# Vision tower with routed experts on one core: residual updates moved in the drain of the attention layers, and the experts' first product moved by one step

### What is the reference?

```python
def _L1_attn_ref(hidden, ...):
    x = hidden
    x = x + global_latent_attn(rmsnorm(x, norm1_w), g_wq, g_kv_down, g_k_up, g_v_up, g_wo)
    x = x + local_gqa_attn(rmsnorm(x, norm2_w), l_wq, l_wk, l_wv, l_wo)
    return x

def _L1_ffn_ref(x, prototypes, B, A, bias, temp):
    xf = x.reshape(-1, IN_DIM)
    ...
    dists = jnp.sqrt(jnp.maximum(d2, 0.0))
    w = jax.nn.softmax(-dists / t, axis=1)
    topw, topi = jax.lax.top_k(w, 2)
    topw = topw / jnp.sum(topw, axis=1, keepdims=True)
    for tslot in range(2):
        idx = topi[:, tslot]
        wt = topw[:, tslot:tslot + 1]
        h = jnp.einsum('nri,ni->nr', B[idx], xf)
        y = jnp.einsum('nor,nr->no', A[idx], h) + bias[idx]
        out = out + wt * y
    return out.reshape(*lead, OUT_DIM)

h = h + _L1_attn_ref(_layernorm(h), ...)
h = h + _L1_ffn_ref(_layernorm(h), ...)
```

### What was edited?

There are two parts. On PE, first_maps runs with a lag of four steps where it was five, at the same place in the step. On DVE, in the drain of the layers from step total + 3 on, the residual of tile t - 7 is computed at the end of step t, behind the division of tile t - 6, where it was computed at the start of step t + 1; step total + 3 does both that of tile t - 8 and that of tile t - 7.

```diff
@@ -835,8 +835,8 @@
                 turn_x(t - 2, s)
             if has(5):
                 turn_shares(t - 5, 1 - s)
-            if has(5):
-                first_maps(t - 5, (r + 3) % 4)
+            if has(4):
+                first_maps(t - 4, r)
             if has(2):
                 compare(t - 2, (r + 2) % 4)
             if has(6):
@@ -1470,7 +1470,8 @@
                     set_up()
                 if has(3):
                     sum_squares(t - 3, 1 - s)
-                if has(8):
+                draining = isinstance(t, int) and t >= total + 3
+                if has(8) and not (draining and t > total + 3):
                     residual(t - 8, s, late(8))
                 if has(1):
                     normalise(t - 1, 1 - s, late(1))
@@ -1484,6 +1485,8 @@
                     late_sum(t)
                 if has(6):
                     divide(t - 6, s)
+                if draining and has(7):
+                    residual(t - 7, 1 - s, late(7))
 
             over(dve, step, counts, DEPTH, PEEL, 4, 4, 0, tail)
             rest()
```

### What does the profiler show before the change?

How to read it: one execution, slowest core, us unless ns; L and a number is a source line. 1 busy time by engine, 2 the same in 40 slices (tenths; PEclk the granted TensorE clock), 3 DMA queues, 4 the chain that set the end, 5 groups by cost and what they waited for, 6 DMA issues and landing times. The chain is left out here.

```text
span 1174.8 us, 29611 instructions
## 1 busy us (share of the span) xinstructions
PE 1059.0 (90%) x8293; PEld 727.9 (62%) x8293; DVE 948.2 (81%) x2999; ACT 764.7 (65%) x1930; POOL 357.7 (30%) x1154
## 2 busy tenths in 40 slices
PE   7999999998799999405999999999999998899998
PEld 5667777776444444104787555555555555799997
DVE  3999898987477699898545799999999997777774
ACT  2777787877343499895432778878877778444442
POOL 1135555562000000000002434434445553443340
PEclk9999999999899999856999999999999999899999
DMA  5111111100000046582000100000000000000000
GB/s 214 55 42 44 51 51 42 54 27 1 1 0 0 25 172 204 181 254 91 1 0 1 45 1 0 0 0 2 3 1 0 0 0 2 11 28 24 25 27 32
DMA packets 23724, 50.22 MB, mean 43 GB/s; under 512 B 3536, under 2 KB 8688, under 8 KB 23664
## 3 DMA queue, kind: packets, MB, share of 16 engines
q1 hardware_dynamic: 23520, 48.72, 12.6%
q10 hardware_dynamic: 144, 0.79, 0.2%
HBM read 32.72 MB, written 16.78 MB: 42 GB/s over the span
## 5 line engine op out<-in xcount | busy, mean ns | idle before, releaser
L1191 PE MATMUL layer_pj<-ffn_gate,layer_xT 128*128 128x384 f32 x256 | 99.7, 512 | 1.4 <-ACT layer_xT L1267 1.4
L355 PE MATMUL patch_hy<-patch_w_patch,patch_patches 128*128 128x256 f32 x384 | 89.6, 384 | 1.1 <-DMA patch_patches<-in_patches 1.1
L1578 PE MATMUL wide_prod<-x_all,ffn_gate 128*128 (+1 forms) x192 | 86.1, 606 | 0.7 <-ACT x_all L1611 0.7
L1578 PE MATMUL wide_prod<-x_all,ffn_up 128*128 (+1 forms) x192 | 82.6, 592 | 0.0
L355 PEld LDWEIGHTS patch_hy<-patch_w_patch,patch_patches 128*128 128x128 f32 x384 | 71.5, 193 | 10.4 <-DMA patch_w_patch<-in_w_patch 1.8
L1933 PE MATMUL down_out<-ffn_down,x_all 128*128 128x256 f32 x312 | 69.1, 382 | 2.8 <-ACT x_all L1917 2.5
L1273 ACT ACTIVATE layer_probs<-layer_sc 128x512 f32<-128x512 f32 x128 | 69.5, 595 | 1.9 <-PE layer_sc L1213 0.4
L1367 POOL TENSOR_TENSOR layer_sumsq<-layer_sumsq,layer_half_eps 128x20 f32<-128x20 f32 x64 | 18.4, 287 | 159.9 <-ACT layer_guess L1310 159.9
L1933 PEld LDWEIGHTS down_out<-ffn_down,x_all 128*128 128x128 f32 x312 | 58.1, 190 | 13.3 <-ACT x_all L1917 3.4
L1617 ACT COPY gate<-wide_prod 128x512 f32 (+1 forms) x48 | 28.1, 586 | 56.7 <-PE wide_prod L1578 56.7
L1578 PEld LDWEIGHTS wide_prod<-x_all,ffn_up 128*128 128x128 f32 x192 | 36.5, 190 | 45.9 <-issue 44.0
(11 more groups left out here) (286 smaller groups left out, 3074.2 us busy)
## 6 DMA issues: line engine op xcount, KB each, us to landing
patch_patches<-in_patches SPq DMA_DIRECT2D x32, 384.0 KB, 3.1
up_rows_dram<-wide_magic_x SPq DMA_DIRECT2D x48, 256.0 KB, 2.0
x_all<-up_rows_dram SPq DMA_DIRECT2D x24, 512.0 KB, 4.5
out<-experts_result SPq DMA_DIRECT2D x32, 128.0 KB, 1.7
patch_w_patch<-in_w_patch ACTq DMA_DIRECT2D x1, 768.0 KB, 6.0
patch_ffn_raw<-in_ffn_gate SPq DMA_DIRECT2D x1, 768.0 KB, 6.5
patch_ffn_raw<-in_ffn_up SPq DMA_DIRECT2D x1, 768.0 KB, 7.9
patch_ffn_raw<-in_ffn_down SPq DMA_DIRECT2D x1, 768.0 KB, 9.2
```

What stands on the lines that cost most here:

```text
L355: mm = pe.matmul(hy[:, 0:D], patches[:, s, c], w_patch[:, c], start=c == 0, stop=c == PC - 1)
L1191: mm = pe.matmul(pj[:, 0:QKV], xT[:, s, c], w_qkv[late][:, c], start=c == 0, stop=c == KC - 1)
L1578: mm = pe.matmul(prod[:, oc], w[:, c, oc * P:(oc + 1) * P], x_all[:, bass.ds(g * TPG, TPG), c * P:(c + 1) * P], start=c == 0, stop=c == KC ...
```

### How long did it take before?

| | before |
|---|---|
| median of 3 runs | 1178.01 us |
| lowest, highest | 1175.57, 1179.36 us |
| the profiled execution's own time | 1176.59 us |
| its span | 1174.8 us |
| mean granted clock | 0.964 |
| PE busy | 1059.0 us (90%) |
| DVE busy | 948.2 us (81%) |
| ACT busy | 764.7 us (65%) |
| POOL busy | 357.7 us (30%) |

### What was expected?

The prediction took PE (TensorE) to bound the experts' steady stage: +60 us of idle time, less about 3 us at the border and 1.5 at the last step, net +56, 1234 us; forecast 1236 us, range 1225 to 1260.

### What happened to the run time?

Change in run time: +5.0%.

| | before | after |
|---|---|---|
| median | 1178.53 us (6 runs) | 1237.11 us (6 runs) |
| lowest, highest | 1175.57, 1180.94 us | 1233.43, 1241.39 us |
| span of the profiled execution | 1174.8 us | 1235.9 us |
| PE busy | 1059.0 us | 1069.8 us |

The kernel became slower: the ratio is 1.0504, with a 95% interval of 1.0484 to 1.0524. All engines run the same 29611 instructions as before, and PE's busy time grew by only 10.8 us; the rest of the 61.1 us by which the span grew is idle time.

The account below looks back on a forecast made before the run.

Parts of the forecast that it names:

- PE bounds the experts' stage: Experts' steady stage: over 100 us PE is busy for all of them at full clock, DVE for 75, ACT for 44.
- closed chain: Each experts' step: PE goes on 2.3 us after turn_x started instead of 0.33, about 1.95 us of new idle time.
- 31 steps, +60 us: Experts' stage: about 1.95 us of new idle time in each of 31 steps, +60 us in all.
- The border gives back 3 us: Border of layers and experts: earlier residuals and the first product in PE's idle gap give back an estimated 3 us.
- the shorter last step 1.5: End of the experts' stage: the shorter last step gives back about 1.5 us.
- the filled gap: Border, PE busy only 6.22 of 10 us: first product placed there, with earlier residuals, gives back an estimated 3 us.
- The clock: Experts' steady step: PE busy 5.05 of 7.0 us, 72%, could at times lose clock, adding some 10 to 25 us.
- The way to the other side: ACT copies the old tile before this step's turn_x; only the border's 4 us gain stays, 1174 us; chance of faster 0.03.

### Why was the prediction right?

**The main cause.** The kernel takes 58.6 us longer (1178.53 to 1237.11) because the experts' first product, a step sooner on PE, waits in each step for ACT's copy of the previous tile's product out of the one bank, and ACT, in its program order, comes to this copy only behind work that waits for PE's transposes of the same step. In the trace of the changed kernel PE waited for this copy 31 times, 49.7 us in all, and the step grew from 5.05 to 6.99 us. Putting ACT's copy at the head of its step, with the product left in its sooner place, brought the time to 1174.64 us. Putting it one operation forward, ahead of ACT's normalising of a later tile alone, brought 1219.61 us and waits of 36.3 us. So the loss follows what stands ahead of the copy on ACT. With the product alone moved the kernel took 1238.59 us, with the residuals alone moved 1178.27.

**"PE bounds the experts' stage."** Right. It was busy for all of the 100 us from 1050 to 1150 us at full clock before, and for 76.03 of them after, so idle time put into it had nowhere to be hidden. With ACT's copy at the head of its step it is busy for all 100 again.

**"Each step gets a closed chain, 2.3 us from turn_x to the product instead of 0.33."** In the chain, PE transposes the rows, ACT copies them and the shares, normalises a later tile and copies the product before, and then PE goes on. Right in mechanism, and in the two steps read out of the trace after it takes 2.17 and 2.22 us. The rows that the forecast was read from add up to 2.23 us at the end of the copy, which it rounded up to 2.3. They lay the normalising and the copy end to end; in the trace after the copy begins at 1070.95 us, while the normalising is recorded until 1071.06. The step grew by 1.94 us, forecast 1.95. That is closer than the parts were: the chain grew by less (some 1.85 us), and the product itself takes 2.05 us behind a wait instead of 1.95, which the forecast did not have and which makes up for it. The Trainium skill, "PSUM — Partial Sum Buffer", section "Engine vs sequencer instructions", says that the queues of ScalarE, VectorE and GpSimd are strict FIFO (an engine takes its instructions in program order); the trace agrees: ACT's copy, whose data had lain ready since PE's step before, starts 0.66 us behind ACT's copy of the shares, and with nothing but a change of order it ran ahead of the transposes.

**"31 steps, +60 us."** Nearly. From the first tile's product to the last one's, 31 intervals took 155.33 us before and 213.78 after: +58.5. The 25 in the middle grew by 48.6, as forecast. The last three grew by 4.2 and not 5.9, since ACT has no rows left to copy or to normalise there and the chain is shorter (5.57 us for the last step); the first three grew by 5.6, with parts of them at half clock in both traces.

**"The border gives back 3 us, the shorter last step 1.5."** The weakest term, hidden by the size of the other. The moved residuals took 2.1 us off the layers' drain in the trace (22.3 for 24.4 us from the last projection to the last output). With the residuals alone moved, little of it reached the experts: PE waited 1.49 us for shares from DVE, which was busy 9.25 of 10 us at the border and finished them 0.5 us later behind the last projection than before, and the first transpose of shares came only 0.7 us sooner behind the last projection (26.3 for 27.0 us). The way from there to the last result is 2.8 us shorter in that one trace, but 2.0 of them lie in the first tile's step, whose product took 3.62 us before, at a granted clock of 0.82 to 0.84, and 1.95 us at 1.00. The times of that kernel show no gain (ratio 1.0008, interval 0.9990 to 1.0026). Whether the moved residuals are worth anything stays open. The step with no product left, at the end, is 1.2 us shorter (5.14 to 3.90 us from the shares' transpose to the last bias product). That the filled gap gave something by itself is not shown: with the waits removed and both parts kept, the way from the last projection of the layers to the last result took 188.6 us in its trace, with the residuals alone 187.5, before 190.3.

**The clock.** The danger named, that a PE busy 72% of the step would lose its clock, did not come true at large: the granted clock was 1.00 over 1050 to 1150 us. It was at 0.83 from 1010 to 1030 us, where one interval from product to product took 8.58 us, 1.6 above the steady one; but at the border it had been low before the change too, at 0.82 and 0.84 from 1000 to 1020 us. In the trace of the product moved alone it fell once more in mid-stage, and that step took 10.2 us. Its 31 intervals took 218.06 us, 4.3 more than the 213.78 with both parts, so the lower end of the named 10 to 25 us was not reached by either.

**The way to the other side** (ACT copies the old tile before it stands on this step's transpose, 1174 us) was closed by ACT's program order. It is just what the copy at the head of ACT's step made true, and that took 1174.64 us. That the two numbers agree is in part luck: 1174 counts on a gain of 4 us at the border, and in the trace of that kernel the way from the last projection to the last result is only 1.7 us shorter than before (188.6 for 190.3), while another 1.6 us lie ahead of the change.

**The sum.** Of the 61.1 us between the two profiled spans, 3.9 lie ahead of the change, in stages that it doesn't touch; the drain gave back 2.1; the stage from the layers' last output on took 59.3 more. That is 57.2 us from the change in these two traces, forecast 56. The medians differ by 58.6. That the median, 1237.11 us, stands only 1.1 us from the forecast 1236 is partly luck: it owes something to the 2 us allowed for the clock and to the spread of the runs, 8 us between the shortest and the longest.

### What carries over to other kernels?

When a stage of a software pipeline moves by a step on one engine, look up the partner that empties its buffer, and count what stands ahead of that partner's instruction in its own step: if something there waits for the first engine in the same step, the two engines take turns instead of overlapping, though the second may be mostly idle (ACT was busy for 44% of the time from 1050 to 1150 us before, and for 32% after). With the single buffer here both orders had to move together: product a step sooner, and its copy at the head of the step. A gap that repeats in every step looks like a missing buffer, as the Trainium skill has it in "Perfetto Trace Analysis", section "Identifying Performance Opportunities" (consistent bubbles can mean that there isn't enough room for the next tile); here the gap came of the one bank and the order together, and a change of the order alone took the waits for the copy from 49.7 us to 0.5. A second bank wasn't tried.

### What was not expected of the hardware?

In one of three traces with a gap in every step, the clock fell once in mid-stage. It is the trace of the product moved alone (windows: busy us and instructions of PE, PEld, DVE, ACT, POOL; granted clock; DMA):

```profile
1040.00:1050.00 10.00, 8.07 (x60) 7.41 (x61) 4.42 (x25) 2.77 (x10) 2.67 (x8) 0.93 0.05 16
1050.00:1060.00 10.00, 8.36 (x50) 6.96 (x52) 3.96 (x23) 2.21 (x7) 1.96 (x6) 0.73 0.04 14
```

The second product of that step (by the maps A) took 3.78 us instead of 1.99, nearly twice as long, as at 1.2 instead of 2.4 GHz, and the step 10.2 instead of 6.96 us. PE's wait for the copy just ahead of the fall was the longest of the trace:

```profile
1047.15 2.56 PE L805 MATMUL layer_ao<-experts_xT,experts_b_maps 128*128 128x128 f32 x16 [1.93 <-ACT experts_firstT L877]
```

But the kernel with both parts had a wait of 1.93 us at the same tile too, at 1043.64 us, and kept the full clock behind it; so the traces don't tell why this one lost it.

Outside the change, too, runs of one kernel differ by 5 to 9 us, and in the profiled ones part of it lies ahead of any code that the change touches. It goes along with the granted clock of the first 40 us: 1.00 in the two traces in which the layers' first projection came at 631.3 and 631.6 us, 0.96 and 0.91 in the others, where it came at 632.9 to 637.3 us. So the 0.3% by which the kernel with the copy first stands below the one before can't be read as the worth of the sooner product: in the two single traces, 1.6 of the 3.3 us between their spans lie ahead of it.
